# Attention run as 32 units in one sequence, with the second half's projections placed inside the units

### What is the reference?

```python
x = x + attn(cond(x, f, f, w, u, cond_512), Wq, Wk, Wv, Wo)     # layer 0, the part that changes
x = x + ffn(cond2(x, ...), ...)                                  # quantised feed-forward
x = x + ssd(cond(x, ...), ...)                                   # layer 1
x = x + experts(cond2(x, ...), ...)

def attn(x, Wq, Wk, Wv, Wo):                                     # x (4, 256, 256)
    q, k, v = ((x @ W.T).reshape(4, 256, 16, 16).transpose(0, 2, 1, 3) for W in (Wq, Wk, Wv))
    att = einsum("bhtd,bhsd->bhts", q, k) / 4 + triu_mask
    z = einsum("bhts,bhsd->bhtd", softmax(att), v)
    return z.transpose(0, 2, 1, 3).reshape(4, 256, 256) @ Wo.T
```

### What was edited?

The 32 units form one sequence on each engine. The second half's two query and two key tiles are projected one by one into PSUM bank 5 in units 9 to 12, its four value tiles in pairs in units 17 and 18 (bank 5 is free there, since those units turn only 128 keys). ScalarE and VectorE copy them out in the same units. The turned weights of units 4 to 15 lie in other memory, as the second half's queries are now written earlier. Three units (6, 15, 24) take two gate parts instead of one, so that all 35 parts stand in 32 units. TensorE issues the scores of unit u+1 before it turns unit u-1 (before: unit u). VectorE adds an output projection at the end of unit 4i+7, behind the gate part; before, it did so one unit later, behind the maxima.

```diff
-        pt = [[arena[:, o * K:(o + 1) * K] for o in w] for w in ((14, 16), (13, 15))]
+        pt_first = [arena[:, o * K:(o + 1) * K] for o in (14, 16)]
+        pt_last = [arena[:, o * K:(o + 1) * K] for o in (13, 15)]
+        pt_mid = [R[:, 3, c] for c in range(NCH)]
+
+        def pt(u):
+            return (pt_first if u < 4 else pt_mid if u < 16 else pt_last)[u % 2]
+
...
-            def queries(c):
-                for mt in range(CT):
-                    act.wait_ge(S["pe_q"], CT * c + mt + 1)
-                    for e in range(2):
-                        sc.activation(qT[e][:, c, mt, :], bank(mt), ACT.Copy, scale=hmask[:, e:e + 1]).then_inc(S["act_q"], 1)
+            def queries(c, mt, b):
+                act.wait_ge(S["pe_q"], CT * c + mt + 1)
+                for e in range(2):
+                    sc.activation(qT[e][:, c, mt, :], bank(b), ACT.Copy, scale=hmask[:, e:e + 1]).then_inc(S["act_q"], 1)
 
             def pt_copy(u):
                 tt = (u // 4) % 2
                 act.wait_ge(S["pe_pt"], u + 1)
                 if u >= 2:
                     act.wait_ge(S["pe_z"], u - 1)
+                if u == 4:
+                    act.wait_ge(S["dve_tern"], 3)
                 n = 512 * (tt + 1)
-                sc.activation(pt[u // 16][u % 2][:, 0:n], PSB[:, 4 * HALF:4 * HALF + n], ACT.Copy).then_inc(S["act_pt"], 1)
+                sc.activation(pt(u)[:, 0:n], PSB[:, 4 * HALF:4 * HALF + n], ACT.Copy).then_inc(S["act_pt"], 1)
...
-            for c in range(2):
-                queries(c)
-                for w in range(16):
-                    u = 16 * c + w
-                    weigh(u)
-                    if w:
-                        pt_copy(u - 1)
-                    if w % 2 and w >= 3:
-                        turned_sums(u // 2 - 1)
-                    if u + 4 * c < 7 * FRAME:
-                        gate_part(u + 4 * c)
-                if c:
-                    sc.preload_act_table(ACT.Sigmoid)
-                pt_copy(16 * c + 15)
-                if c:
-                    sigmoid_x(1, 0)
-                turned_sums(8 * c + 7)
-                if c == 0:
-                    for n in range(16, 20):
-                        gate_part(n)
+            for mt in range(CT):
+                queries(0, mt, mt)
+            for u in range(32):
+                weigh(u)
+                if u:
+                    pt_copy(u - 1)
+                if u in (9, 10):
+                    queries(1, u - 9, 5)
+                if u % 2 and u >= 3:
+                    turned_sums(u // 2 - 1)
+                for n in PARTS[u]:
+                    gate_part(n)
+            sc.preload_act_table(ACT.Sigmoid)
+            pt_copy(31)
+            sigmoid_x(1, 0)
+            turned_sums(15)
...
-            def keys(c):
-                for mt in range(CT):
-                    dve.wait_ge(S["pe_k"], CT * c + mt + 1)
-                    done(v.tensor_copy(kT[:, c, mt, :], bank(2 + mt)), "dve_k")
-
-            def values(c):
-                for i in range(4 * c, 4 * c + 4):
-                    dve.wait_ge(S["pe_v"], i + 1)
-                    done(v.tensor_copy(vv[:, i, :, 0:HD], bank(4 + i % 4, D).rearrange("p (h d) -> p h d", h=NH)), "dve_v")
+            def keys(c, mt, b):
+                dve.wait_ge(S["pe_k"], CT * c + mt + 1)
+                done(v.tensor_copy(kT[:, c, mt, :], bank(b)), "dve_k")
+
+            def values(i, src, made):
+                dve.wait_ge(S["pe_v"], made)
+                done(v.tensor_copy(vv[:, i, :, 0:HD], src.rearrange("p (h d) -> p h d", h=NH)), "dve_v")
...
-            for c in range(2):
-                for w in range(16):
-                    u = 16 * c + w
-                    if w % 2 and w >= 3:
-                        inverse_sums(u // 2 - 1)
-                    maxima(u)
-                    if w % 2 == 0 and w >= 4:
-                        normalise(u // 2 - 2)
-                    if u in (1, 2, 3):
-                        ternary(u - 1)
-                    if w % 4 == 0 and w >= 8:
-                        add_attention(u // 4 - 2)
-                    if u + 4 * c < 7 * FRAME:
-                        gate_part(u + 4 * c)
-                inverse_sums(8 * c + 7)
-                normalise(8 * c + 6)
-                if c == 0:
-                    gate_part(16)
-                add_attention(4 * c + 2)
-                if c == 0:
-                    gate_part(17)
-                normalise(8 * c + 7)
-                if c == 0:
-                    gate_part(18)
-                add_attention(4 * c + 3)
-                if c == 0:
-                    keys(1)
-                    gate_part(19)
-                    values(1)
+            for u in range(32):
+                if u % 2 and u >= 3:
+                    inverse_sums(u // 2 - 1)
+                maxima(u)
+                if u % 2 == 0 and u >= 4:
+                    normalise(u // 2 - 2)
+                if u in (1, 2, 3):
+                    ternary(u - 1)
+                for n in PARTS[u]:
+                    gate_part(n)
+                if u in (11, 12):
+                    keys(1, u - 11, 5)
+                if u in (17, 18):
+                    for i in (2 * u - 30, 2 * u - 29):
+                        values(i, PS[:, 5, 256 * (i % 2):256 * (i % 2) + 256], 2 * u - 28)
+                if u % 4 == 3 and 7 <= u < 31:
+                    add_attention((u - 7) // 4)
+            inverse_sums(15)
+            normalise(14)
+            add_attention(6)
+            normalise(15)
+            add_attention(7)
...
-            def projections(ch):
-                pe.wait_ge(S["dve_A"], ch + 1)
-                if ch:
-                    pe.wait_ge(S["act_exp"], 64)
-                for mt in range(CT):
-                    for qk in range(2):
-                        acc(bank(2 * qk + mt), [(wqkv[:, qk, kt, mt * P:(mt + 1) * P], A[:, kt, ch * HALF:(ch + 1) * HALF])
-                                                for kt in range(CT)], "pe_q" if qk == 0 else "pe_k")
-                pe.wait_ge(S["act_cond"], 1)
-                pe.wait_ge(S["dve_winv"], 1)
-                if ch:
-                    pe.wait_ge(S["act_pt"], 16)
-                    pe.wait_ge(S["dve_x"], 4)
-                for i in range(4 * ch, 4 * ch + 4):
-                    acc(bank(4 + i % 4, D), [(A[:, kt, i * P:(i + 1) * P], wqkv[:, 2, kt, :]) for kt in range(CT)], "pe_v")
+            def query_or_key(ch, mt, qk, b):
+                acc(bank(b), [(wqkv[:, qk, kt, mt * P:(mt + 1) * P], A[:, kt, ch * HALF:(ch + 1) * HALF]) for kt in range(CT)],
+                    "pe_q" if qk == 0 else "pe_k")
+            def value(i, dst):
+                acc(dst, [(A[:, kt, i * P:(i + 1) * P], wqkv[:, 2, kt, :]) for kt in range(CT)], "pe_v")
+            pe.wait_ge(S["dve_A"], 1)
+            for mt in range(CT):
+                for qk in range(2):
+                    query_or_key(0, mt, qk, 2 * qk + mt)
+            pe.wait_ge(S["act_cond"], 1)
+            pe.wait_ge(S["dve_winv"], 1)
+            for i in range(4):
+                value(i, bank(4 + i, D))
+            def second_half(u):
+                if u == 9:
+                    pe.wait_ge(S["dve_A"], 2)
+                    pe.wait_ge(S["act_pt"], 8)
+                    query_or_key(1, 0, 0, 5)
+                if u == 10:
+                    pe.wait_ge(S["act_q"], 6)
+                    query_or_key(1, 1, 0, 5)
+                if u == 11:
+                    pe.wait_ge(S["act_q"], 8)
+                    query_or_key(1, 0, 1, 5)
+                if u == 12:
+                    pe.wait_ge(S["dve_k"], 3)
+                    query_or_key(1, 1, 1, 5)
+                if u in (17, 18):
+                    if u == 17:
+                        pe.wait_ge(S["act_pt"], 16)
+                    else:
+                        pe.wait_ge(S["dve_v"], 6)
+                    for i in (2 * u - 30, 2 * u - 29):
+                        value(i, PS[:, 5, 256 * (i % 2):256 * (i % 2) + 256])
...
+                if u == 16:
+                    pe.wait_ge(S["act_q"], 8)
+                    pe.wait_ge(S["dve_k"], 4)
...
+                if u == 12:
+                    pe.wait_ge(S["dve_k"], 4)
+                if u == 20:
+                    pe.wait_ge(S["dve_v"], 8)
...
+                if u in (16, 20):
+                    pe.wait_ge(S["dve_v"], 6 if u == 16 else 8)
...
-            for c in range(2):
-                projections(c)
-                pe.wait_ge(S["act_q"], 4 * (c + 1))
-                pe.wait_ge(S["dve_k"], 2 * (c + 1))
-                pe.wait_ge(S["dve_v"], 4 * (c + 1))
-                for w in range(18):
-                    u = 16 * c + w
-                    if w < 16:
-                        scores(u)
-                    if 1 <= w < 17:
-                        turn(u - 1)
-                    if w >= 2:
-                        values(u - 2)
-                    if w in (7, 11, 15):
```

(27 more changed lines are left out.)

### Where does the old version spend its time?

The page is one execution under the profiler, slowest core; times in us unless marked ns, Lnnn a source line. Parts: engine busy times, 40 slices in busy tenths (PEclk is TensorE's granted clock), DMA queues, the critical chain, the costliest instruction groups (busy, mean ns, idle before and its releaser), DMA issues.

```text
span 717.3 us, 13912 instructions
## 1 busy us (share of the span) xinstructions
PE 557.5 (78%) x5668; PEld 403.4 (56%) x5668; DVE 405.2 (56%) x597; ACT 370.4 (52%) x791; POOL 147.3 (21%) x115
## 2 busy tenths in 40 slices
PE   0187868577967686668999999998639999999980
PEld 0044546454545571345564556666528999997560
DVE  5889998868899367883755545453461121111223
ACT  6986887457786615754557555644321222222212
POOL 1000000000000125841009555520010322322210
PEclk9995687785597999988999999998758999999996
DMA  9500000000000100000000000000049999889825
GB/s 354 163 1 1 1 1 1 1 0 1 1 1 1 30 1 1 0 1 1 1 3 2 2 3 2 3 2 2 31 164 383 422 419 379 307 329 339 309 124 190
DMA packets 18479, 71.38 MB, mean 100 GB/s; under 512 B 4848, under 2 KB 9968, under 8 KB 14704
## 3 DMA queue, kind: packets, MB, share of 16 engines
q1 hardware_dynamic: 15408, 64.20, 23.6%
q0 software_dynamic: 1920, 5.25, 2.0%
q10 hardware_dynamic: 1088, 1.05, 0.4%
HBM read 65.77 MB, written 4.72 MB: 98 GB/s over the span
## 4 chain that ended last, share of the span: by engine, by line
PE 56%; DVE 26%; ACT 10%; issue 4%; DMA 2%; POOL 1%; SPq 0%; ACTq 0%; DVEq 0%; POOLq 0%
PE PS L1416 41%; DVE nmx L1017 3%; DVE arena L930 3%; DVE arena L927 3%; PE PS L1891 2%; PE PS L1454 2%; PE PS L1960 2%; ACT arena L604 1%; PE PS L1667 1%; DVE A L949 1%; PE PS L1532 1%; ACT arena L764 1%; DVE arena L1121 1%; PE PS L1492 1%; DMA arena<-ypair 1%
## 5 line engine op out<-in xcount | busy, mean ns | idle before, releaser
L1416 PE MATMUL PS<-arena 128*128 128x128 f32 (+6 forms) x1376 | 162.1, 296 | 17.1 <-DVE arena L1121 10.1
L1416 PEld LDWEIGHTS PS<-arena 128*128 128x128 f32 (+4 forms) x1376 | 129.3, 167 | 43.0 <-issue 26.1
L604 ACT ACTIVATE arena<-PS,nmx 128x128 f32<-128x128 f32 (+1 forms) x128 | 52.1, 424 | 44.8 <-DVE nmx L1017 44.8
L1469 PE MATMUL PS<-ident,arena 128*128 128x128 f32 x192 | 37.6, 350 | 32.6 <-ACT arena L591 30.5
L1364 DVE TENSOR_TENSOR R<-arena,PS 128x128 f32<-128x128 f32 x16 | 4.6, 288 | 89.3 <-ACT arena L858 89.2
L1469 PEld LDWEIGHTS PS<-ident,arena 128*128 128x128 f32 x192 | 29.1, 181 | 40.4 <-ACT arena L604 25.7
L383 POOL TENSOR_SCALAR arena<-ident,gcol 128x128 f32<-128x128 f32 x4 | 2.4, 601 | 234.0 <-DMA gcol<-in_gcol 234.0
L443 POOL TENSOR_TENSOR arena<-arena 128x1024 f32<-128x1024 f32 x16 | 37.8, 2367 | 41.1 <-DVE arena L1203 33.1
L475 POOL DMA_INDIRECT ypair<-arena,oid x20 | 19.8, 988 | 122.5 <-ACT arena L864 122.5
L1416 PE MATMUL PS<-arena,R 128*128 128x256 f32 x192 | 44.2, 380 | 0.6 <-ACT arena L864 0.6
L1416 PEld LDWEIGHTS PS<-arena,R 128*128 128x128 f32 x192 | 35.2, 190 | 5.1 <-issue 1.0
(11 more groups left out here) (299 smaller groups left out, 1202.9 us busy)
## 6 DMA issues: line engine op xcount, KB each, us to landing
arena<-in_moe SPq DMA_DIRECT2D x23, 1408.0 KB, 6.6
arena<-in_moe SPq DMA_DIRECT2D x23, 768.0 KB
inproj<-in_inproj SPq DMA_DIRECT2D x1, 1344.0 KB, 10.5
arena<-in_fT SPq DMA_DIRECT2D x1, 1024.0 KB, 4.9
xT<-in_xT SPq DMA_DIRECT2D x1, 1024.0 KB, 5.4
R<-in_w1T SPq DMA_DIRECT2D x1, 1024.0 KB, 7.4
R<-in_w2T SPq DMA_DIRECT2D x1, 1024.0 KB, 9.4
R<-in_w3T SPq DMA_DIRECT2D x1, 1024.0 KB, 11.5
```

The lines of the kernel that those rows point to most:

```text
L604: sc.activation(pr[u % 2][:, j, 0:n], PS[:, 2 * (u % 2) + j // 2, (j % 2) * 256:(j % 2) * 256 + n], ACT.Exp, bias=nmx[:, u % 2, j:j + 1], ...
L1416: last = mm(dst, l, r, start=(n == 0), stop=(n == len(pairs) - 1))
L1469: last = nc.tensor.transpose(PSB[:, 4 * HALF + c:4 * HALF + c + P], pr[u % 2][:, j, k * P:(k + 1) * P], ident[:])
```

### How fast was the old version?

| | |
|---|---|
| median of 3 runs | 719.65 us (717.43, 719.65, 817.45) |
| profiled execution, its own time | 719.14 us |
| its span in the trace | 717.3 us |
| busy over the span | PE 557.5, DVE 405.2, ACT 370.4, POOL 147.3 us |
| mean granted TensorE clock | 0.875 of full speed |

### What was predicted before the run?

The prediction took VectorE to bound the attention units. Its terms, -10 us of idle time between the halves, -4.5 for earlier scores and +3 given back, made -11.5 us: 708 us, 8 times in 10 between 700 and 714.

### Faster or slower?

Run time went down by 2.5%.

The changed kernel takes 701.28 us, the median of 5 runs (699.44 to 704.95), against 719.65 us. The ratio is 0.9751, with a 95% interval of 0.9724 to 0.9778: faster by 2.5%, some 18 us. The ratio compares fast executions alone and leaves out the one of 817.45 us of the kernel before. In a second comparison the two kernels took 720.96 and 702.98 us, ratio 0.9768 (0.9734 to 0.9801).

The account below looks back on a forecast made before the run.

Parts of the forecast that it names:

- VectorE bounds the units, and its busy time is a floor: In attention VectorE is busy 162.2 of 185.3 us; no VectorE work is removed, so 162.2 us stays as a floor.
- The idle time between the halves goes, about 10 us of 11.75: Between units 15 and 16, about 10 us of VectorE's 11.75 us idle time was expected to go.
- The idle time between the halves is the drain and the refill: Between the halves VectorE waits for the key projection (3.1 us), ScalarE's reciprocal (2.9 us) and, among others, unit 16's scores.
- Early scores are worth 4 to 5 us: Scores issued one turn earlier shorten the 10.4 us that maxima wait for them; 4 to 5 us of it counted.
- 3 us are given back by the earlier additions and the shared bank: VectorE may wait for TensorE at earlier additions, seven times, and units 12 and 18 share a bank: 3 us lost.
- The sum: Over the whole kernel: -10 - 4.5 + 3 = -11.5 us, from 719.65 to 708 us.
- The way to the slower side: Early additions and the one bank stall VectorE about 2 us in each of seven units, leaving about 721 us.
- The way to 702 us by the clock: Nearly all idle time goes and TensorE's clock in the units nears 0.80 from 0.69 and 0.70: about 702 us.

Follow-up runs that it names:

- late additions: Changed kernel with output projections added one unit later, behind the maxima and normalisation: 701.50 us, ratio 0.9741; in a second comparison 702.53 us, ratio 0.9753.
- the square of four: Halves apart or one sequence, each with scores late or early, all with additions one unit later, on one chip: 719.88, 710.84, 711.89 and 701.50 us.

### Why was the prediction right in its range and wrong in its sum?

The main cause: VectorE sets the pace of attention, and the change took away half of its idle time there, 23.6 us to 12.3 us with its busy time unchanged at 164 us. The drain behind the last unit fell by another 2.7 us. Two edits did this in about equal parts, each known to 3 to 4 us either way. Joining the halves alone, with the old order in the units, made 719.88 into 710.84 us; issuing each unit's scores one step earlier alone, with the halves apart, made it 711.89 us; both together 701.50 us.

- **VectorE bounds the units, and its busy time is a floor.** Right. It is busy 164.1 us before and 164.0 us after (the prediction's 162.2 us stops one unit short of the last). The projections moved into the units fitted beside it: the key and value copies waited 1.2 us for TensorE in all.
- **The idle time between the halves goes, about 10 us of 11.75.** Right for that stretch: 0.24 us is left. As the worth of joining the halves, which is 9.0 us alone, the nearness is in part luck. With the halves joined and the old order kept, 11.5 us of idle time went between the halves, 5.1 us came up inside the units, and the drain behind the last unit fell from 12.5 to 9.8 us. The prediction let that drain stay. In all six traces of kernels with one sequence it is 9.8 us; there 3.7 us of VectorE's gate products stand between the maxima of the last two units, and none before. No run isolates that.
- **The idle time between the halves is the drain and the refill.** Right in the trace before: 3.1 us belong to the last small steps of the first half, 2.9 us to ScalarE's reciprocal, 3.1 us to the key projection and 2.1 us to the next unit's scores. With the changed kernel made to finish unit 15 before unit 16, and nothing else, the median rose by 7.8 to 9.5 us, by which of the changed kernel's two medians is taken, and the last addition came 6.8 us later. A drain alone thus can cost nearly as much as joining the halves gives; its share in the kernel before was not isolated from what stood behind it.
- **Early scores are worth 4 to 5 us.** This step failed: alone they gave 8.0 us, in the joined sequence 9.3 us. The prediction took about half of the 10.4 us that the maxima waited for scores, with no row for the half. Of these, 3.4 us stood ahead of units 0 and 16 and stayed; the 7.0 us inside the units went wholly. With the halves apart VectorE's idle time in the units fell by 4.5 us, as other waits grew, and that alone is the predicted size; the stretch between the halves and the last drain shortened by 1.8 and 1.1 us besides, which the sum had no term for. With the halves joined, where the maxima waited 11.2 us for scores, its idle time in the units fell by 8.0 us. In the old order the scores stood on TensorE behind a turn that waited for ScalarE's copy, and behind values, turned sums and a projection, though their own condition (the exponentials two units back) was met before all of that.
- **3 us are given back by the earlier additions and the shared bank.** Right in the stage: the additions cost it 2.1 and 2.9 us in two pairs of traces, as VectorE waited 4.9 and 5.7 us for output projections instead of 2.2 and 2.6. In the whole time only 0.45 us is seen, within the scatter. For the shared bank VectorE waited 1.2 us and TensorE 2.8 and 1.5 us.
- **The sum.** -10 - 4.5 + 3 = -11.5 us to 708 us; measured 701.28 us, inside 700 to 714 by 1.3 us, so the width of the range held it and not the sum. Measured on the whole time, with late additions, joining gave -9.0 us and the early scores on top of it -9.3 us; the early additions cost nothing that is seen. The early scores are thus the term that was sized too small, by 4.8 us, and the 3 us given back don't appear. The outcome, over 2% faster, had been given a chance of 0.27.
- **The way to the slower side,** early additions stalling VectorE about 2 us in each of seven units, did not come. They are early in six units, and in the first trace of the changed kernel VectorE waited three times for a projection: 0.3 and 2.5 us in units, 2.2 us in the last drain.
- **The way to 702 us by the clock.** The time came out there, and the granted TensorE clock from unit 0 to unit 31 rose from 0.72 to 0.78, but the runs don't bear out the clock as the cause. The same code for the first sixteen units took 83.5, 83.5 and 83.7 us in three traces at clocks of 0.73, 0.79 and 0.79, and the sixteen units behind took 84.9 us at 0.82 and 83.9 us at 0.76. With early scores alone the two halves shortened by 2.6 and 2.0 us at 0.69 and 0.72, against 0.69 and 0.71 before. The stretch between them and the drain, which lost 1.8 and 1.1 us, were at a higher clock (0.87 against 0.80, 1.00 against 0.87), so a part of these may be the clock's.

### What carries over to other kernels?

In a pipeline over several engines, look at what stands ahead of the instruction that feeds the bounding engine, and compare its own wait condition with the waits of what is ahead of it. If its condition is met earlier, move it up: here that one reordering, without any work removed, was worth about as much as joining the two halves (8.0 against 9.0 us). When a wait is listed with its total, split it by place: of the 10.4 us for scores 3.4 stood ahead of the first unit of each half and stayed, and the other 7.0 went wholly. Then look at the idle time of the bounding engine and not at that wait alone, as other waits can grow in its place (here by 2.5 us), and look at the drains at the ends too, which shorten with it. And when a change makes two edits, the two traces show both effects but not their shares: run the square of four.

### What did the runs show of the hardware?

The part behind attention, which no kernel here changes, took 468.4 us before (span minus the start of the last addition), and between 467.0 and 470.7 us in the other seven traces. So a difference of 2 us in one stage, seen in two pairs of traces, can vanish from the medians; such a size is better read in the stage. The stage repeats more closely: its last addition starts at 234.22 and 233.53 us in two traces of the changed kernel, at 231.33 and 231.40 us in two with late additions, while whole executions of the changed kernel spread from 699.44 to 704.95 us.

The granted clock is a mean over two levels, 1.2 and 2.4 GHz. By an estimate from the means, 0.72 of full speed in attention before is full speed for 44% of the stretch (0.72 = 0.5 + 0.5 x 0.44), and 0.78 after is 56%. The Trainium skill, page "TensorE: Matmul & The Clock Gate", Part 1, says that the default state is the throttled one and that activity releases it. The rise to 0.78, with about the same matmul work in 176.3 instead of 187.6 us, is in line with that, but doesn't show it: the same code in the same 83.5 us was granted 0.73 in one trace and 0.79 in another. In these sixteen units, where VectorE sets the pace, that difference in clock left the length as it was.
